# Self-attention: two of four heads masked by VectorE with their maxima, the other two maxima in pairs

## What was changed

Heads 0 and 1 keep the mask by TensorE. Their two parts are reduced over both heads at once: two instructions in place of four. Heads 2 and 3 get no mask from TensorE: VectorE adds a mask from SBUF to the scores, negates the sum, writes it to SBUF (`p1`, `p0`) and takes the minimum, in one instruction for each part. ScalarE's exponentials of these heads read from there, in place, with a scale of -1, and no longer from PSUM. The wait of the next scores for all exponentials becomes one for all maxima (`max_done`) and, for heads 0 and 1, their own exponentials. The wait of `p0` and `p1` for the transposes (`t_done`) is added to VectorE.

```diff
--- before.py
+++ after.py
@@ -95,6 +95,7 @@
         ones = sb("ones", [128, R])
         bq = sb("bq", [128, KC, 1])
         bk = sb("bk", [128, KC, 1])
+        mask_rows = sb("mask_rows", [R, 2, R])
 
         const_ready = sem("const_ready")
         bias_in = sem("bias_in")
@@ -144,6 +145,7 @@
         def transposed(g, unit):
             return (pt0[:, g % 2, :, R:T], pt1[:, g % 2, :, :], pt0[:, g % 2, :, 0:R])[unit]
 
+        MASKED, MOST = 2, 3.0e38
         ZBIAS, ZBIAS_PART = (3, 4), {3: (0, 1), 4: (2, 3)}
         ZB, QK = 2 * T, 2 * T + 8
         WU, KB, MP = 0, KC, KC + 1
@@ -262,22 +264,17 @@
                 if not within(n, STEPS):
                     return
                 wait(pe, zc_done, m + 1)
-                last = G - 1
-                for h in range(last):
+                for h in range(MASKED):
                     wait(pe, exp_done, G * (n - 1) + h + 1)
                     pe.matmul(ps_s[0:R, h, R:T + R], identity_b[:], mask[:, :, :], start=True, stop=False, skip_group_check=True)
-                wait(pe, exp_done, G * n)
+                wait(pe, max_done, G * n)
                 for h in range(G):
                     rows = slice(C * h, C * h + C)
-                    pe.matmul(ps_s[0:R, h, 0:T], zs[rows, g, R:T], xt[rows, odd, g, :], start=(h == last), stop=False, skip_group_check=True)
+                    pe.matmul(ps_s[0:R, h, 0:T], zs[rows, g, R:T], xt[rows, odd, g, :], start=(h >= MASKED), stop=False, skip_group_check=True)
                 for h in range(G):
                     rows = slice(C * h, C * h + C)
-                    mm = pe.matmul(ps_s[0:R, h, T:T + R], zs[rows, g, 0:R], xt[rows, odd, g, 0:R], start=False, stop=(h < last),
-                                   skip_group_check=True)
-                    if h < last:
-                        mm.then_inc(s_done, 1)
-                pe.matmul(ps_s[0:R, last, R:T + R], identity_b[:], mask[:, :, :], start=False, stop=True,
-                          skip_group_check=True).then_inc(s_done, 1)
+                    pe.matmul(ps_s[0:R, h, T:T + R], zs[rows, g, 0:R], xt[rows, odd, g, 0:R], start=False, stop=True,
+                              skip_group_check=True).then_inc(s_done, 1)
 
             def t(n, g, unit):
                 if not within(n, STEPS):
@@ -399,7 +396,7 @@
 
             pe.wait_ge(prep_act, 1)
             z(0, 0, 0, 1)
-            pe.wait_ge(const_ready, 8)
+            pe.wait_ge(const_ready, 10)
 
             def steps(i, odd):
                 b = 2 * i + odd
@@ -455,8 +452,10 @@
                 for h in heads:
                     wait(act, max_done, G * n + h + 1)
                     for c in (1, 0):
-                        src = ps_s[0:R, h, 0:T] if c else ps_s[0:R, h, T:T + R]
-                        e = act.activation((p1 if c else p0)[:, g, h, :], src, ACT.Exp, bias=nmax[:, g % 2, c, h:h + 1],
+                        p = (p1 if c else p0)[:, g, h, :]
+                        scores = ps_s[0:R, h, 0:T] if c else ps_s[0:R, h, T:T + R]
+                        src, sign = (scores, 1.0) if h < MASKED else (p, -1.0)
+                        e = act.activation(p, src, ACT.Exp, scale=sign, bias=nmax[:, g % 2, c, h:h + 1],
                                            accum_out=rsum[:, g % 2, c, h:h + 1])
                     e.then_inc(exp_done, 1)
 
@@ -561,13 +560,25 @@
             first_z()
 
         def vector(dve):
-            def smax(n, g, heads):
+            def smax(n, g):
+
                 if not within(n, STEPS):
                     return
-                for h in heads:
-                    wait(dve, s_done, G * n + h + 1)
-                    dve.tensor_reduce(nmax[:, g % 2, 1, h:h + 1], ps_s[0:R, h, 0:T], AX.X, ALU.max, negate=True)
-                    dve.tensor_reduce(nmax[:, g % 2, 0, h:h + 1], ps_s[0:R, h, T:T + R], AX.X, ALU.max, negate=True)\
+                wait(dve, t_done, 3 * (n - 3))
+                wait(dve, s_done, G * (n + 1))
+                dve.tensor_reduce(nmax[:, g % 2, 1, 0:MASKED], ps_s[0:R, 0:MASKED, 0:T], AX.X, ALU.max, negate=True)
+                dve.tensor_reduce(nmax[:, g % 2, 0, 0:MASKED], ps_s[0:R, 0:MASKED, T:T + R], AX.X, ALU.max, negate=True)\
+                   .then_inc(max_done, MASKED)
+
+            def masked_max(n, g):
+
+                if not within(n, STEPS):
+                    return
+                for h in range(MASKED, G):
+                    dve.tensor_tensor_reduce(out=p1[:, g, h, :], in0=ps_s[0:R, h, 0:T], in1=mask_rows[:, :, :].rearrange("p a t -> p (a t)"),
+                                             scale=-1.0, scalar=MOST, op0=ALU.add, op1=ALU.min, accum_out=nmax[:, g % 2, 1, h:h + 1])
+                    dve.tensor_tensor_reduce(out=p0[:, g, h, :], in0=ps_s[0:R, h, T:T + R], in1=mask_rows[:, 1, :],
+                                             scale=-1.0, scalar=MOST, op0=ALU.add, op1=ALU.min, accum_out=nmax[:, g % 2, 0, h:h + 1])\
                        .then_inc(max_done, 1)
 
             def inverse(n, g):
@@ -621,7 +632,7 @@
                 wait(dve, stored, 16 * b)
                 dve.tensor_scalar(xn[:, c, :], r[:, c, :], mv[:, c, 0:1], rstd[:, c, :], ALU.subtract, ALU.mult).then_inc(xn_done, 1)
 
-            dve.wait_ge(const_ready, 9)
+            dve.wait_ge(const_ready, 11)
             dve.wait_ge(bias_in, 32)
             for k in range(KC):
                 dve.tensor_scalar(bk_all[:, k, :], ones[:], bk[:, k, :], None, ALU.mult).then_inc(spread, 1)
@@ -686,9 +697,9 @@
                     inverse(n - 1, (g - 1) % NG)
                     if g % 2 == 0 and not (isinstance(n, int) and n == STEPS + 2):
                         yl(n - 4, g, 1 - odd)
-                    smax(n, g, (0, 1))
+                    smax(n, g)
                     pt_copy(n - 2, (g - 2) % NG, 1)
-                    smax(n, g, (2, 3))
+                    masked_max(n, g)
                     if g % 2 == 0:
                         yl(n - 3, (g - 3) % NG, y_odd)
                     if isinstance(n, int):
@@ -719,15 +730,18 @@
             pool.memset(identity[:], 1.0).then_inc(const_ready, 1)
             pool.memset(mask[:], 0.0).then_inc(const_ready, 1)
             pool.memset(mhalf[:], -0.5).then_inc(const_ready, 1)
-            pool.wait_ge(const_ready, 5)
+            pool.memset(mask_rows[:], 0.0).then_inc(const_ready, 1)
+            pool.wait_ge(const_ready, 6)
             pool.affine_select(out=identity[:], in_=identity[:], compare_op=ALU.is_equal, fill=0.0, base=0,
                                pattern=[[-1, 128]], channel_multiplier=1).then_inc(const_ready, 1)
             pool.affine_select(out=mask[:], in_=mask[:], compare_op=ALU.is_ge, fill=NEG, base=0,
                                pattern=[[0, 2], [-1, R]], channel_multiplier=1).then_inc(const_ready, 1)
-            pool.wait_ge(const_ready, 7)
+            pool.affine_select(out=mask_rows[:, 1, :], in_=mask_rows[:, 1, :], compare_op=ALU.is_ge, fill=NEG, base=0,
+                               pattern=[[-1, R]], channel_multiplier=1).then_inc(const_ready, 1)
+            pool.wait_ge(const_ready, 9)
             pool.tensor_copy(identity_b[:], identity[0:R, 0:R]).then_inc(const_ready, 1)
             pool.memset(ones[:], 1.0).then_inc(const_ready, 1)
-            pool.wait_ge(const_ready, 9)
+            pool.wait_ge(const_ready, 11)
 
             def early(n):
 
```

## What the kernel has to compute

```python
q = jnp.einsum('bthc,oc->btho', xh, Wq) * scale
k = jnp.einsum('bthc,oc->btho', xh, Wk) * scale
v = jnp.einsum('bthc,oc->btho', xh, Wv)
scores = jnp.einsum('bihc,bjhc->bhij', q, k)
scores = jnp.where(j > i, -jnp.inf, scores)
attn = jax.nn.softmax(scores, axis=-1)
y = jnp.einsum('bhij,bjhc->bihc', attn, v).reshape(b, t, d)
return y @ Wu.T + bu
```

## Baseline

| what | value |
|---|---|
| median of 3 runs | 1409.38 us |
| lowest of the three | 1404.38 us |
| the profiled execution's own time | 1403.68 us |
| its span in the trace | 1401.7 us |
| busy in the span | PE 98%, DVE 62%, ACT 52%, POOL 41% |
| 180 to 300 us, busy of 120 us | PE 120.00, PEld 90.66, DVE 108.98, ACT 102.56, POOL 84.22 |
| reciprocals of self-attention from 60 to 330 us | 53, one a step |

### One profiled run, no edit

How to read it: one execution, slowest core, us unless ns; L and a number is a source line. 1 busy time by engine, 2 the same in 40 slices (tenths; PEclk the granted TensorE clock), 3 DMA queues, 4 the chain that set the end, 5 groups by cost and what they waited for, 6 DMA issues and landing times.

```text
span 1401.7 us, 28348 instructions
## 1 busy us (share of the span) xinstructions
PE 1370.4 (98%) x9969; PEld 1203.7 (86%) x9969; DVE 862.9 (62%) x1911; ACT 731.7 (52%) x2005; POOL 574.7 (41%) x475
## 2 busy tenths in 40 slices
PE   7999999999989999999999999999999999999997
PEld 3677777777789999999999888999999999999775
DVE  4589989999745555654664372445443454536697
ACT  4588888888565566566656454222222222322232
POOL 2567767676556665656566520000000000010264
PEclk9999999999999999999999999999999999999999
DMA  6114323336288899889999963011010100000363
GB/s 215 38 44 107 105 77 80 105 103 170 80 216 184 215 221 218 188 220 210 208 199 226 214 177 102 0 27 27 0 26 0 26 13 20 31 1 31 105 188 121
DMA packets 141651, 159.07 MB, mean 113 GB/s; under 512 B 70400, under 2 KB 78592, under 8 KB 141568
## 3 DMA queue, kind: packets, MB, share of 16 engines
q1 hardware_dynamic: 133888, 157.96, 44.7%
q10 hardware_dynamic: 7680, 0.03, 0.4%
HBM read 106.57 MB, written 35.80 MB: 102 GB/s over the span
## 4 chain that ended last, share of the span: by engine, by line
PE 63%; issue 3%; DMA 3%; POOL 2%; DVE 1%; ACT 1%; POOLq 0%; SPq 0%; ACTq 0%; DVEq 0%
PE banks L1603 16%; PE banks L1632 11%; PE banks L1040 9%; PE banks L1056 8%; PE banks L1634 6%; PE banks L1025 5%; PE banks L1072 5%; DMA s_x1t<-x_halves 1%; POOL o_r L2178 1%; PE banks L1010 1%; PE banks L2064 1%; DMA x_halves<-s_ahead_halves 1%; PE banks L1088 1%; POOL o_rstd L2186 1%; PE banks L2095 0%
## 5 line engine op out<-in xcount | busy, mean ns | idle before, releaser
L459 ACT ACTIVATE s_p<-banks,a_nmax 112x224 f32<-112x224 f32 (+1 forms) x512 | 198.5, 413 | 58.4 <-DVE a_nmax L570 58.3
L757 POOL TENSOR_TENSOR s_p<-s_p,a_rinv 112x896 f32<-112x896 f32 (+1 forms) x128 | 164.7, 1308 | 116.9 <-DVE a_rinv L578 113.8
L1577 POOL CAST m_hi<-w_raw 128x2048 fp32r<-128x2048 f32 x1 | 2.3, 2265 | 407.7 <-PE banks L1603 407.7
L1720 ACT ACTIVATE f_gate<-f_gate 128x448 f32<-128x448 f32 x90 | 52.1, 579 | 198.7 <-DVE f_gate L1843 198.7
L1438 POOL TENSOR_TENSOR s_ct<-s_ct_raw,s_ct 128x750 fp32r<-128x750 f32 x60 | 108.3, 1835 | 111.5 <-ACT s_ct L1159 111.5
L1840 DVE TENSOR_TENSOR f_gate<-banks,f_xg_early 128x448 f32<-128x448 f32 x45 | 28.1, 624 | 189.6 <-PE banks L1634 189.6
L1445 POOL TENSOR_TENSOR x_cx_lo<-s_cx_raw,x_cx_hi 125x512 fp32r<-125x512 f32 x96 | 121.4, 1305 | 27.2 <-ACT x_cx_hi L1187 27.1
L569 DVE TENSOR_REDUCE a_nmax<-banks 112x1 f32<-112x224 f32 x256 | 97.7, 382 | 23.1 <-PE banks L275 22.4
L459 ACT ACTIVATION_READ_ACCUMULATOR s_p<-banks,a_nmax 112x1 f32 x512 | 111.8, 218 | 0.0
L292 PEld LDWEIGHTS banks<-identity,s_p 112*112 112x112 f32 x768 | 87.7, 134 | 21.6 <-issue 2.1
L292 PE MATMUL banks<-identity,s_p 112*112 112x112 f32 x768 | 105.0, 260 | 1.2 <-POOL s_p L757 0.7
(11 more groups left out here) (254 smaller groups left out, 3635.3 us busy)
## 6 DMA issues: line engine op xcount, KB each, us to landing
s_ct_raw<-in_ct SPq DMA_DIRECT2D x16, 1500.0 KB, 7.5
s_cx_raw<-in_cx SPq DMA_DIRECT2D x16, 1344.0 KB
a_xt<-in_xt SPq DMA_DIRECT2D x16, 448.0 KB, 6.4
a_xrow<-in_x SPq DMA_DIRECT2D x16, 448.0 KB, 5.8
a_xres<-in_x SPq DMA_DIRECT2D x16, 448.0 KB, 6.8
x_scratch<-a_xn SPq DMA_DIRECT2D x16, 448.0 KB, 3.3
out<-o_y SPq DMA_DIRECT2D x28, 256.0 KB, 2.0
s_ahead<-x_scratch SPq DMA_DIRECT2D x14, 448.0 KB
```

Of the source, the lines that this page charges most:

```text
L459: e = act.activation((p1 if c else p0)[:, g, h, :], src, ACT.Exp, bias=nmax[:, g % 2, c, h:h + 1], accum_out=rsum[:, g % 2, c, h:h + 1])
L757: pool.tensor_tensor(p[:, g, :, :], p[:, g, :, :], inv, ALU.mult).then_inc(norm_done, 1)
```

## Expected

No engine alone but a ring of waits through TensorE, VectorE and ScalarE was to bound self-attention. Per step, 0.4 to 0.5 us waiting and 0.15 us work saved, 0.3 us pairing lost: 64 x 0.3 = 19 us, so 1388 us (1374 to 1410).

## Timing with the edit

The edit cost 0.93% of the run time.

The changed kernel is slower: 1419.91 us median (1417.17 to 1421.63), against 1407.56 us for the kernel before in the same comparison. The ratio is 1.0093, with a 95% interval of 1.0069 to 1.0116, so some 13 us were lost where 19 us were forecast to be won. The four executions of the kernel before hold one of 4735.66 us, which its median includes and the ratio does not; that is why the ratio of the two medians alone would be 1.0088. The profiled execution of the changed kernel has a span of 1419.7 us.

The account below looks back on a forecast made before the run.

Parts of the forecast that it names:

- a ring from the last exponential to the next scores: Self-attention: waits through TensorE, VectorE and ScalarE, closed once in each of 64 steps, set the time; about 5.1 us a step.
- VectorE's wait for the scores (0.41 us): Self-attention, each step: VectorE's idle time before scores, 0.41 us, should go once the next scores no longer follow the last exponential.
- its gain of 0.4 to 0.5 us a step: Self-attention: waiting expected to go by freeing two banks as soon as the maxima are taken, 0.4 to 0.5 us a step.
- Freeing the banks early: Scores of self-attention: two banks freed once the maxima are taken, so the next scores no longer follow the last exponential.
- The pairing's delay: ScalarE's first exponential waits for both paired maxima, about 0.95 us in place of 0.61 us: 0.3 us a step lost.
- The masked maximum: VectorE's read, add and write for heads 2 and 3: some 0.4 us expected for 224 elements.
- The feared slowing beside GpSimd: VectorE's two-input operation writing SBUF beside GpSimd's normalisation: 0.25 us more on each of four, above 5.4 us a step.
- the other side: Strongest way to a slower kernel: masked maxima slowed beside GpSimd, VectorE above 5.4 us a step, kernel at 1425 us.

## Afterwards

### Why the prediction was wrong

The prediction was 1388 us, 19 us faster; measured were 1419.9 us, 13 us slower, outside its range. (From the median of 1409.38 us before, 19 us less would be 1390; the forecast is 2 us lower, and nothing hangs on it.) The main cause is the pairing of the maxima. It makes ScalarE's first exponential start 1.94 us after the scores in place of 1.47 us, and ScalarE's results then reach TensorE late. With the pairing undone and everything else of the change kept, the kernel took 0.9985 of the time before (interval 0.9968 to 1.0003); with the pairing alone added to the kernel before, 1.0080 (1.0056 to 1.0103).

**What bounds the kernel: the step that failed first.** The prediction held that no engine sets the time and that a ring from the last exponential to the next scores does. TensorE's own program set it. In the trace before, TensorE's products in these steps wait for no other engine in the list of waits from 180 to 300 us; its weight loads have only "issue" gaps of at most 0.2 us. With one group of four transposes done twice in each step, 0.38 us more from start to start, the kernel took 1.68% longer, 23.7 us, which is all of the 24 us added. The prediction had taken VectorE's wait for the scores (0.41 us) for time on the path, and with it its gain of 0.4 to 0.5 us a step. It was the slack of an engine that waits for the bound one: the change did make it smaller, from 7.3 to 4.0 us in 120 us, and a step became longer, not shorter. The Trainium skill, in "Perfetto Trace Analysis", section "Identifying the Most-Contended Engine", warns that matmul busy time is no good measure of how near TensorE is to its limit, and names weight-load occupancy as one of two better ones. The trace agrees with the warning: with the pairing alone added, TensorE's weight loads waited for ScalarE 23 times from 180 to 300 us, and its products were still busy for 119.83 us of 120, against 120.00 before. The weight loads were busy for 90.66 of 120 us before, 76%, in a stretch in which the doubled transposes found no room; the measurement decides.

**Freeing the banks early gives nothing by itself.** The change lets the next scores start without the last two heads' exponentials. But TensorE comes to those scores when its own program lets it. The scores of the next even step start 4.07 us after the projection's first product, against 4.13 before; the one mask product fewer on that way (0.09 us) accounts for what little there is. No run frees the banks and changes nothing else. With two mask products left out of the kernel before, and the wait for the last exponential kept, the time fell to 0.9972 (0.9952 to 0.9993), and what stopped it there was not that wait alone: the output projection began 0.05 us after ScalarE had opened its bank. The early banks can be of use where the exponentials are late already: with the pairing alone added and the old wait kept, the same way took 4.23 us, some 0.1 us more in two steps.

**The ring that the prediction did not see.** TensorE also takes results of ScalarE that come after the exponentials in ScalarE's order: a copy of transposed probabilities, and the bias written into the PSUM bank of the output projection, which "opens" that bank for TensorE. Before, the bank was open 0.17 us before TensorE came to it, in every second step, and a product can follow an opening by 0.05 us, so 0.12 us was all the slack. The change makes that chain 0.59 us longer: 0.47 us by the later first exponential, 0.12 us behind it. 0.59 - 0.12, less 0.06 us that TensorE saves between the projection and the scores, is 0.41 us for two steps. Over the 28 pairs from the 8th step's scores to the 64th's that gives 11.5 us, and the traces differ by 11.8 us there; over all 64 steps it would be 13.1 us, the size of the measured loss. Neither of two other orders dodged the wait. With the bank opened ahead of the copy the time was 1.0073 (1.0048 to 1.0097) of the time before and two steps took 10.52 us, since the transposes, which need the copy, then came 0.24 us late. With the high parts of the probabilities' product with the values copied by ScalarE one head earlier, the late start of 0.39 us of TensorE's next query product went, the projection waited 0.39 us longer, and the ratio was 1.0095 (1.0062 to 1.0128).

**The pairing's delay: seen, but mis-sized and put on a path with room.** The prediction counted 0.3 us and set it against gains that did not exist. It is 0.47 us. Most of it is length, and that it had right: 0.95 us from the first maximum to the first exponential where it was 0.61 us, since two instructions over 448 and 224 elements (624 and 381 ns) must both end, and before one over 224 and one over 112 (382 and 262 ns). The 0.13 us that it left out come with the change's wait for the scores of all four heads: its first maximum starts 0.99 us after the scores (243.49 against 242.50), in the kernel before 0.86 us (243.16 against 242.30), and with the pairing alone, which waits for two heads, 0.90 us (239.48 against 238.58). Two instructions of VectorE fewer won nothing: with the pairing alone the kernel was slower.

**The masked maximum: right.** About 0.4 us was expected for 224 elements, 384 ns were measured, with 83 ns more for reading the accumulator. From start to start a head's two masked maxima take 0.50 us, the two plain ones that they replace 0.48 us. The feared slowing beside GpSimd, by which the prediction reached 1425 us as the other side, did not occur: the longest of 102 took 390 ns. That the kernel came out near those 1425 us has another cause.

**Exponentials from SBUF: not counted.** They take 491 ns where those of the same kernel from PSUM take 447 (224 elements), and 393 where those take 353 (112 elements). These means set heads 2 and 3 against heads 0 and 1, and in the kernel before, all from PSUM, the later heads were recorded longer too; but the distance from one start to the next grew alike, for heads 2 and 3, from 0.42 to 0.465 us and from 0.33 to 0.37 us. Four of them lie in the chain, 0.17 us, of which 0.12 us shows between the first exponential and the opened bank (4.35 to 4.47 us); the opening itself was 0.05 us shorter (0.61 against 0.66 us), and why is open. The Trainium skill, in "VectorE: DVE Perf Modes", section "The TRN2 errata — SBUF-src ops pay a fixed extra latency per instruction", says that this penalty is a fixed cost of each instruction and not a factor; its table's 224 against 172 cycles at 1.2 GHz would be an estimate of 43 ns by that page. The trace agrees: 44 and 40 ns at two sizes. This fits the unpaired form, which has two mask products fewer on TensorE and is no faster than the kernel before beyond its interval: its ScalarE chain is 4.46 us, and leads. With two mask products left out and all exponentials from PSUM the chain was 4.34 us and two steps took 9.94 us, against 10.06. No run changed the source of the exponentials alone, so this part is argued.

### What to carry to other kernels

Ask which engine never waits for another one, before adding up what others wait: the wait of an engine for its input can be slack and no cost, as VectorE's 0.41 us was here. Merging two instructions makes the first consumer wait for the whole of both, 0.95 us in place of 0.61 us here, so merge where no one is waiting for the first result. When one wait is taken away and the time stays, look whether the next wait grew by the same amount: here 0.39 us went at one product and 0.39 us came at the next, since both had one late source, and what helped was to start its chain earlier.

### What the runs showed of the hardware

The masked maximum with its reduction over PSUM (384 ns for 224 elements) costs about as much as a plain maximum over the same elements (382 ns), with a separate accumulator read of 83 ns, and GpSimd's multiplications, which ran beside it, did not slow it (379 to 390 ns over 102 of them). A product of TensorE started 0.05 us after ScalarE had ended the write into its bank. A second group of four transposes added 0.38 us to a step, where a single one shows 0.32 us from start to start. Why these differ is open: no run here separates the two.
